# Ten passes of a four-engine software pipeline written as a loop with register counts instead of straight code

**Profile.** One profiled execution on the slowest core, in us unless ns is written; L12 is line 12 of the kernel. 1 busy time (PEld: TensorE's weight loads), 2 busy tenths in 40 slices (PEclk: granted clock), 3 DMA queues, 4 the chain that ended last, 5 costly groups with the idle time before them and its releaser, 6 DMA issues.

```text
span 1724.3 us, 38162 instructions
## 1 busy us (share of the span) xinstructions
PE 1545.2 (90%) x10344; PEld 835.7 (48%) x10344; DVE 1437.8 (83%) x3653; ACT 1231.8 (71%) x4066; POOL 1037.9 (60%) x1054
## 2 busy tenths in 40 slices
PE   7998998898888889888762999999999999999996
PEld 2344443344433444344332555556666666666664
DVE  4588898988889898888986687888888888888887
ACT  4788877878788787877662676777767777777762
POOL 3114567666676667665676775666656666665664
PEclk9999999999999999898875999999999999999997
DMA  9545787765667476643255676889999999999998
GB/s 247 91 111 126 171 156 169 181 163 150 149 143 190 121 121 148 154 119 88 92 132 149 185 205 178 244 239 287 307 288 305 295 328 289 335 292 326 312 291 288
DMA packets 304123, 352.02 MB, mean 204 GB/s; under 512 B 48804, under 2 KB 254596, under 8 KB 298084
## 3 DMA queue, kind: packets, MB, share of 16 engines
q1 hardware_dynamic: 260516, 261.02, 56.9%
q0 software_dynamic: 41120, 85.81, 16.3%
q10 hardware_dynamic: 2336, 3.54, 0.6%
HBM read 179.70 MB, written 180.01 MB: 209 GB/s over the span
## 4 chain that ended last, share of the span: by engine, by line
PE 46%; POOL 23%; issue 18%; DVE 5%; SPq 3%; ACT 3%; DMA 2%; POOLq 0%; ACTq 0%; DVEq 0%
POOL pairs_by_group L511 16%; PE bank L875 13%; PE bank L885 12%; PE bank L866 7%; POOL X L505 7%; PE bank L893 4%; PE bank L907 2%; PE bank L776 2%; PE bank L835 2%; PE bank L738 1%; PE bank L786 1%; SPq L625 1%; PE bank L809 1%; SPq L617 1%; SPq L628 1%
## 5 line engine op out<-in xcount | busy, mean ns | idle before, releaser
L511 POOL DMA_INDIRECT pairs_by_group<-ROWS,idx x400 | 416.9, 1042 | 122.1 <-issue 106.3
L538 POOL DMA_INDIRECT results_by_pair<-X,PAIRNO x310 | 308.2, 994 | 179.0 <-issue 99.6
L1032 ACT ACTIVATE X<-bank,X 128x256 f32<-128x256 f32 x693 | 283.3, 471 | 49.2 <-PE bank L875 49.2
L505 POOL TENSOR_TENSOR X<-Z,X 128x448 f32<-128x448 f32 x112 | 147.1, 1313 | 255.8 <-DVE Z L1371 254.4
L875 PE MATMUL bank<-X 64*128 64x256 f32 x1848 | 263.0, 403 | 0.3 <-ACT X L1032 0.3
L885 PE MATMUL bank<-X 128*64 128x256 f32 x1848 | 250.4, 392 | 0.8 <-DVE X L1398 0.8
L776 PE MATMUL bank<-S,WB 128*128 128x448 bf16 x1008 | 226.9, 373 | 0.0
L1025 ACT ACTIVATE X<-bank 128x256 f32<-128x256 f32 x231 | 88.6, 383 | 167.5 <-PE bank L866 167.1
L538 POOL DMA_INDIRECT results_by_pair<-S,PAIRNO x152 | 149.8, 986 | 94.4 <-PE bank L866 65.8
L875 PEld LDWEIGHTS bank<-X 64*128 64x128 f32 x1848 | 159.5, 186 | 50.5 <-issue 39.9
L866 PE MATMUL bank<-ident,X 128*64 128x128 f32 x1848 | 152.9, 286 | 22.3 <-DMA X<-pairs_by_group 17.8
(11 more groups left out here) (231 smaller groups left out, 3040.5 us busy)
## 6 DMA issues: line engine op xcount, KB each, us to landing
X<-weights_by_group SPq DMA_DIRECT2D x231, 258.5 KB
X<-pairs_by_group SPq DMA_DIRECT2D x231, 134.0 KB
pairs_by_group<-PAD SPq DMA_DIRECT2D x15, 1742.0 KB
X<-in_x_dram SPq DMA_DIRECT2D x16, 1568.0 KB, 7.9
block_output<-X SPq DMA_DIRECT2D x112, 224.0 KB, 2.0
ROWS<-block_output SPq DMA_DIRECT2D x16, 1568.0 KB
Z<-results_by_pair SPq DMA_DIRECT2D x15, 1568.0 KB
out_dram<-ROWS SPq DMA_DIRECT2D x14, 1568.0 KB
```

Source lines behind the costliest of these rows:

```text
L505: pool.tensor_tensor(X2[:, j * CW:(j + 1) * CW], Z[:, p.z(j * CW)], X[:, p.x(j * CW, CW)], ALU.add).then_inc(s_x2, 1)
L511: pool.indirect_dma_start(rows, bass.IndirectOffsetOnAxis(ap=idx[0:m, p.odd, k:k + 1], axis=0), ROWS[0:m, p.odd, k, :], None).then_inc(s_s ...
L538: pool.indirect_dma_start(done, bass.IndirectOffsetOnAxis(ap=PAIRNO[:, u, j:j + 1], axis=0), RES[u][:, j, :], None,).then_inc(s_back[u], 16)
L1032: last = A(HB[:, ring % 2, q, :], hidden(q), ACT.Relu, bias=WR[:, ring, at:at + 1])
```

**Old kernel.**

- median of 3 runs: 1726.1 us
- profiled execution, its own time: 1726.1 us
- its span: 1724.3 us
- instructions: 38162
- PE / PEld busy: 1545.2 (90%) / 835.7 (48%)
- DVE busy: 1437.8 (83%)
- ACT busy: 1231.8 (71%)
- POOL busy: 1037.9 (60%)
- instruction queues: 151 packets, 1.65 MB, 0.4% of the DMA engines
- granted TensorE clock, mean: 0.94

**Task.**

```python
x = x + conv_block(ln_over_channels(x))       # x: (32, 64, 56, 56) fp32
t = to_tokens(x)                              # (32, 3136, 64)
t = t + ffn(ln_over_features(t))
return from_tokens(t)

def conv_block(x):
    out1 = bn(conv3x3(sign(x + move1), sign(w3) * mean|w3|)) + x
    out1 = rprelu(out1)
    out2 = bn(conv1x1(sign(out1 + move2), sign(w_pw) * mean|w_pw|)) + out1
    return rprelu(out2)

def ffn(h):                                   # 8 experts, one per token
    probs = softmax(x @ gate_w + gate_b)
    idx = argmax(probs); prb = probs[idx]
    pos = running count of the token within its expert
    kept = pos < ceil(1.25 * T / 8)
    hmid = relu(x @ w1[idx] + b1[idx])        # 64 -> 256
    y = hmid @ w2[idx] + b2[idx]              # 256 -> 64
    return nan_to_num(y * prb * kept)
```

**Change tried.** In the two functions that drive the passes of the first stage, part of the Python loop becomes a loop that the engine's sequencer runs, two passes to an iteration. On PE, ACT and DVE the passes 4 to 13 are 5 iterations; on POOL the passes 4 to 15 are 6. Inside, `p.n` is an expression of the loop's register, so the counts of the waits and the addresses `(p.n % 4) * HW` in X and `(p.n % 3) * HW` in Z are worked out by register instructions, and `wait_apart` adds its instruction. Parity (`odd`) stays a Python integer. The order of the work on each engine is the same.

```diff
--- before.py
+++ after.py
@@ -385,7 +385,12 @@
             if constants:
                 eng.wait_ge(constants, 1)
 
-            for i in range(-1, PAIRS + 1):
+            for i in range(-1, 4):
+                run(i, i % 2)
+            with eng.Fori(0, PAIRS // 2 - 3) as n:
+                run(n * 2 + 4, 0)
+                run(n * 2 + 5, 1)
+            for i in range(PAIRS - 2, PAIRS + 1):
                 run(i, i % 2)
 
         def hidden(q):
@@ -527,7 +532,12 @@
             def run(i, odd):
                 pick = lambda k: Pair(i + k, (odd + k) % 2) if not isinstance(i, int) or 0 <= i + k < PAIRS else None
                 one_pass(pick(0), pick(-1), pick(-2))
-            for i in range(PAIRS + 2):
+            for i in range(4):
+                run(i, i % 2)
+            with pool.Fori(0, PAIRS // 2 - 2) as n_i:
+                run(n_i * 2 + 4, 0)
+                run(n_i * 2 + 5, 1)
+            for i in range(PAIRS, PAIRS + 2):
                 run(i, i % 2)
 
 
```

**Outcome.** The edit cost 0.74% of the run time.

The kernel with the loops takes 1741.0 us (median of 5 runs, 1737.23 to 1746.37) against 1727.05 us (5 runs, 1724.72 to 1729.33): ratio 1.0074, interval 1.0048 to 1.0098. That is about 12.8 us more by the ratio; the two medians lie 14.0 us apart. The profiled execution of it took 1731.6 us, some 9 us under the median, so its trace shows less than half of the loss and is read here for kinds of idle time, not for the sum.

The account below looks back on a forecast made before the run. The prediction took the handoffs between the four engines to bound the convolution stage. 17 handoffs x 0.1 us made 1.7 us a pass, 17 us in ten passes; with a few more, 20 us, hence 1746 us, range 1722 to 1790.

Parts of the forecast that it names:

- its step on the addresses: Convolution stage: addresses with remainder by 3 or 4, worked out behind the wait on idle engines, cost an estimated 0.1 us each.
- Slower, by 20 us: Ten looped convolution passes: register work shows at handoffs, 20 us in all, giving 1746 us; chance of slower 0.71.
- 17 handoffs a pass: Convolution stage: 257 listed waits among DVE, PE and ACT over some fifteen passes in the first 800 us.
- a few: Microseconds added to 17 us for DVE's steps under 0.2 us and the five jumps back, making 20 us in all.
- a count with its wait hides under the work before it: Judged from DVE's later looped stage: a register count with its wait fits under 0.29 us of work.
- The other side: Unrolled convolution code hides fetch delays in gaps; the loop frees 1 us a pass, about 1716 us; chance of faster 0.14.
- the ring: Convolution stage: handoffs between PE, DVE, ACT and POOL bound a pass of about 54 us; no engine is full.

**Why the forecast of the time came out right, and its step on the addresses did not.**

**The main cause.** The loop costs about 12.8 us (1741.0 against 1727.05 us, ratio 1.0074) because the passes of the first stage take their wait counts from registers, with the register instructions that make the counts, and because on ACT and POOL each of many waits becomes an instruction of its own that also increments a semaphore. With these alone, in straight code with no jump back and with constant addresses, the kernel took 1739.5 us against 1729.71, ratio 1.0069 (1.0051 to 1.0087). That is nearly the whole loss. In the whole trace of that program POOL's sequencer runs 535 register instructions where the kernel before runs 331, ACT's 1249 instead of 919 and DVE's 711 instead of 221; instructions for semaphores went from 573 to 681 on POOL and from 579 to 869 on ACT, and from 801 to 796 on DVE.

**Where the delay stands.** The traces also hold when each semaphore was updated. The table has the time from the last update that an instruction waits for to its start, as the median of the cases between 250 and 805 us in which the engine stood idle (line numbers of the kernel before).

| us from release to start | before | loop | straight, registers | straight, counts alone |
|---|---|---|---|---|
| ACT, N (L969, L977) | 0.02 | 0.12 | 0.12 | 0.12 |
| DVE, Z (L1327 / L1333) | 0.02 / 0.02 | 0.09 / 0.13 | 0.09 / 0.13 | 0.02 / 0.02 |
| PE, centring (L738) | 0.04 | 0.13 | 0.13 | 0.04 |
| POOL, add (L505) | 0.07 | 0.45 | 0.46 | 0.33 |

On DVE a wait for a register's count starts the work as fast as before. On ACT and POOL, where the waits are written apart, the delay stays with constant addresses. POOL's first scatter of a pass, behind three such waits, starts up to 1.06 to 1.08 us after its release in these three changed programs, and 0.27 us in the kernel before. This points to the waits written apart. No run kept the register counts and took only these away, so their share is read from the traces and not shown. The delays don't simply add up either: those on DVE and PE cost no time that could be told.

**What bounds the stage.** The prediction said that no engine is full in a pass of 54 us and that handoffs set it. The result agrees: the engines' busy times changed by under 2 us each, except for POOL's (1037.9 to 1051.5 us), and the time rose all the same. POOL's rise is in its 400 scatters. They are busy for 416 to 419 us in the kernel before and in each of the four programs with POOL straight, and for 431 to 434 us in each of the six with POOL's counts in registers. Two scatters in the middle of a pass take about 1.6 us there and 1.0 us before, as means of twelve passes. The runs do not show what makes them longer, nor what it costs.

**Slower, by 20 us.** The direction was right, and 1746 us lies 5 us over the measured 1741.0. The size was 17 handoffs a pass times 0.1 us times ten passes, plus a few; measured it is 12.8 us in all, so 1.3 us a pass and not 2. That the sum came so near is luck in part: it put nearly all of the 20 us on the addresses, whose cost can't be told from nothing, and left out POOL's waits, though POOL makes about half of the loss.

**The address behind the wait.** This step was wrong. The prediction held that a count with its wait hides under the work before it, as between DVE's steps in the later stage, and that what shows is the address with its remainder by 3 or 4, which is worked out behind the wait. Straight code with both counts and addresses in registers lost a ratio of 1.0075 (1.0048 to 1.0103), and with constant addresses 1.0069 (1.0051 to 1.0087). So the counts and their waits carry nearly everything, and what the addresses add is too small for these runs. The delay itself is there and of the size that was put on it: 0.07 to 0.12 us on DVE, PE and POOL, by the table. These runs show no time that was lost to it. The prediction named the instruction that a wait written apart adds and gave it no time; with the count it is 0.10 us on ACT and 0.26 us on POOL's adds. The view that the hiding rested on was not wrong, but it came from DVE, one of the cheap engines: its small steps stand 0.23 us apart in both traces, and with DVE alone looped the ratio is 1.0009 (0.9994 to 1.0024).

**Which engine.** The prediction spread the cost evenly over the handoffs among PE, ACT and DVE and counted none of POOL's. The list of waits that it counted from, the first 800 us of the kernel before, has these two as well:

```profile
POOL X L505 <- DVE Z L1371: 231.0, 47, 26.8
PE bank L805 <- POOL X L505: 33.3, 30, 1.4
```

POOL alone looped costs 1.0042 (1.0024 to 1.0061), the other three together 1.0042 (1.0026 to 1.0059), and of these ACT alone 1.0015 (0.9997 to 1.0032), DVE alone 1.0009 (0.9994 to 1.0024), PE alone 0.9997 (0.9985 to 1.001). POOL's trace shows how it enters: before, 28 of its adds between 250 and 805 us started on DVE's release; looped, 13 do, and 25 start behind up to 0.3 us of idle time with no releaser. In straight code this idle time shrank from 6.1 us with addresses in registers to 2.7 us with constant ones, and the loss stayed, so these gaps are a sign of the cause and not its measure.

**How it becomes time.** This is read from the traces and not isolated by a run. The last scatter of the first stage starts at 975.4 us before and at 980.7 us in the looped kernel, 5.3 us later; the two profiled executions differ by 5.5 us. At a granted clock of 0.97 a pass takes 53.6 us before (mean of three passes) and 54.8 us after (five), but at 0.94 it takes 55.2 us before (four) and 54.7 us after (three). So passes at one clock do not measure the loss. In the passes of all these traces 0.03 less of granted clock goes with about 1.1 us more; behind PE's longest wait in the looped kernel, 4.3 us, it was 0.50, which is 1.2 GHz. With POOL alone looped the mean granted clock of the runs was 0.9385 against 0.942 before, with register counts in straight code 0.9368 against 0.9412. From run to run of one changed kernel, 0.01 of clock went with 7.7 us (84 runs, correlation 0.69), of the kernel before with 1.5 us (53 runs, 0.16). A lower clock can follow from longer waits as well as cause longer passes, so what it carries of the loss stays open.

**The jumps back.** The prediction counted them among "a few" microseconds, and that is as far as they go. They are the most striking thing in the trace: ACT idle for 3.53, 1.70, 1.34 and 1.33 us, and behind the first one PE idle for 4.3 us, its clock at 1.2 GHz, and a pass of 57.9 us. But ACT alone looped has the same stalls (7.4 us in all) at a ratio of 1.0015, ACT straight with the others looped stays at 1.0095 (1.0063 to 1.0126), and straight code with registers loses as much, 1.0075, without a jump. Whoever stops at the largest gap in the trace takes the wrong cause. The stall is a fetch: with a prefetch hint for the jump at the head of the body, the idle ahead of ACT's table load vanished. The Trainium skill, "Runtime: NRT & Kernel Launch", section "Instruction fetch mechanics", says that a taken branch whose target is outside the two-page window has to fetch it before the engine goes on; this case's trace agrees, with 1.33 to 3.53 us a jump on ACT. The Trainium skill names this there as one reason to unroll; here the stalls fell on ACT, which alone in a loop cost at most 0.3%, and the loss had another cause.

**The other side.** The prediction's strongest counter-case, delays of fetching in the straight code that the loop would free, did not come: the time went the other way. In the trace before, ACT idles for issue once for 3.4 and once for 0.9 us and DVE once for 1.4 us between 250 and 805 us: 5.7 us in ten passes even if all of it were on the path, less than the 1 us a pass that it needed.

**What to carry to other kernels.**

A loop around a pipeline of several engines is paid for at its waits: counts from registers, and the instructions that go with them, cost 0.7% here, although each looked hidden on the engine where it was checked. Check that on every engine of the ring, above all where several waits stand together ahead of one instruction (POOL here), and not on the busiest one. And a large idle gap at a loop's jump proves nothing by itself: take the jump away and keep the registers before it is blamed.

**What the runs showed of the hardware that was not expected.**

- A jump back to the head of a long body left ACT idle for 1.33 to 3.53 us; a prefetch hint removed it. PE's matmuls showed no idle for issue between 250 and 805 us, and POOL's jumps no idle that straight code did not have.
- Register counts and addresses cost nothing that can be told on PE alone (0.9997) or DVE alone (1.0009), and 0.42% on POOL alone. Behind a release, work on ACT started 0.12 us later with waits written apart and 0.02 us later with waits that the instruction itself carries; on DVE a register's count left it at 0.02 us.
- A wait of 4.3 us on PE, in which the granted clock fell to 0.50, was followed by some 6 us of work at 1.2 GHz, where the same pair of matmuls took 1.67 us instead of 0.92.
